# Two blocks' fields sent ahead by two queues, and VectorE's help in block 0

**Trace summary.** One profiled execution on the slowest core, in us unless ns is written; L12 is line 12 of the kernel. 1 busy time (PEld: TensorE's weight loads), 2 busy tenths in 40 slices (PEclk: granted clock), 3 DMA queues, 4 the chain that ended last, 5 costly groups with the idle time before them and its releaser, 6 DMA issues.

```text
span 1745.3 us, 32809 instructions
## 1 busy us (share of the span) xinstructions
PE 1651.5 (95%) x7080; PEld 1321.4 (76%) x7080; DVE 1531.1 (88%) x4742; ACT 1365.3 (78%) x4502; POOL 1333.7 (76%) x1036
## 2 busy tenths in 40 slices
PE   0299999999999999999999999999999999999998
PEld 0268788887887788788877888888888878888863
DVE  1249999999999999999989999999999999899884
ACT  1298888888888888888868888888888888888850
POOL 7688888888887888888878888878888876666530
PEclk9999999999999999999999999999999999999999
DMA  3467666776676667767756766776677666766430
GB/s 105 138 146 162 156 139 156 159 161 133 155 161 156 132 155 163 159 133 158 163 119 157 162 136 154 160 160 133 157 162 160 134 154 154 162 130 156 85 73 0
DMA packets 131701, 248.76 MB, mean 143 GB/s; under 512 B 24129, under 2 KB 53057, under 8 KB 131426
## 3 DMA queue, kind: packets, MB, share of 16 engines
q0 software_dynamic: 45056, 138.44, 43.5%
q1 hardware_dynamic: 86498, 109.02, 19.9%
HBM read 100.57 MB, written 12.59 MB: 65 GB/s over the span
## 4 chain that ended last, share of the span: by engine, by line
PE 91%; DVE 2%; POOL 2%; issue 1%; ACT 1%; DMA 1%; SPq 0%; DVEq 0%; ACTq 0%
PE bank L591 30%; PE bank L592 29%; PE bank L593 29%; POOL rows L236 2%; DVE chain L483 1%; ACT work L349 1%; PE bank L667 1%; PE bank L611 1%; DVE run L517 1%; DVE run L543 0%; PE bank L659 0%; PE bank L657 0%; PE bank L658 0%; DMA base<-turned 0%; POOL pair_lo L248 0%
## 5 line engine op out<-in xcount | busy, mean ns | idle before, releaser
L349 ACT ACTIVATE work<-bank,x_rows 128x128 f32<-128x128 f32 x4096 | 1150.0, 389 | 250.4 <-PE bank L593 243.3
L483 DVE SCALAR_TENSOR_TENSOR chain<-bank,x_rows,chain 128x128 f32<-128x128 f32 x3072 | 850.1, 342 | 56.1 <-PE bank L593 47.4
L591 PE MATMUL bank<-w_h,cur_h 128*128 128x512 f32 x2048 | 807.9, 394 | 13.4 <-DVE chain L483 10.1
L592 PE MATMUL bank<-w_h,cur_l 128*128 128x512 f32 x2048 | 798.8, 390 | 0.0
L593 PE MATMUL bank<-w_l,cur_h 128*128 128x512 f32 x2048 | 798.5, 390 | 0.0
L591 PEld LDWEIGHTS bank<-w_h,cur_h 128*128 128x128 f32 x2048 | 384.9, 188 | 126.3 <-DVE chain L483 38.8
L593 PEld LDWEIGHTS bank<-w_l,cur_h 128*128 128x128 f32 x2048 | 385.0, 188 | 81.2
L592 PEld LDWEIGHTS bank<-w_h,cur_l 128*128 128x128 f32 x2048 | 385.3, 188 | 76.0
L262 POOL TENSOR_TENSOR scaled_sum<-work 128x512 f32<-128x512 f32 x256 | 341.1, 1332 | 72.8 <-ACT work L349 64.5
L248 POOL TENSOR_TENSOR pair_lo<-pair_z,pair_hi 128x1024 fp32r<-128x1024 f32 x128 | 328.9, 2570 | 63.6 <-ACT pair_hi L328 36.9
L483 DVE SCALAR_TENSOR_TENSOR chain<-bank,x_rows,scaled_sum 128x128 f32<-128x128 f32 x1024 | 286.1, 342 | 62.6 <-PE bank L593 58.0
(11 more groups left out here) (54 smaller groups left out, 590.0 us busy)
## 6 DMA issues: line engine op xcount, KB each, us to landing
work<-work POOLq DMA_DIRECT2D x256, 512.0 KB, 4.9
rot<-turned SPq DMA_DIRECT2D x256, 256.0 KB, 4.7
base<-turned SPq DMA_DIRECT2D x64, 256.0 KB, 4.6
turned<-columns SPq DMA_DIRECT2D x256, 32.0 KB
last_hl<-turned SPq DMA_DIRECT2D x128, 64.0 KB, 4.3
rows<-tbl,ids_now POOLq DMA_INDIRECT x256, 4.3
turned<-columns SPq DMA_DIRECT2D x256, 16.0 KB
work<-w SPq DMA_DIRECT2D x1, 2048.0 KB, 9.3
```

Of the source, the lines that this page charges most:

```text
L349: mul = act.activation(scaled[:, d, g, N * j:N * j + N], bank[:, U_SCALED[q], N * j:N * j + N], ACT.Copy, scale=x_rows[:, r % 8, f, d:d + 1])
L483: dve.scalar_tensor_tensor(chain[:, d, j, :], bank[:, U_CHAINED[GROUPS * d + g], N * j:N * j + N], x_rows[:, slot % 8, GROUP * (GROUPS + g ...
L591: pe.matmul(acc, wh, hi, start=start, stop=False)
L592: pe.matmul(acc, wl, hi, start=False, stop=False)
```

**Old kernel.**

| | before |
|---|---|
| time, median of 3 (lowest to highest) | 1744.23 us (1743.28 to 1744.66) |
| the profiled execution's own time | 1748.27 us |
| its span | 1745.3 us |
| busy share of the span: TensorE, VectorE, ScalarE, GpSimd | 95%, 88%, 78%, 76% |
| TensorE's share of the chain that ended last | 91% |
| TensorE's waits for GpSimd's `pair_lo` | 75.6 us in 2 waits, the longest 69.5 us |
| TensorE's waits for ScalarE's multiplications into `work` | 2.8 us in 5 |
| TensorE's waits for VectorE's `chain` | 10.1 us in 9 |
| one ScalarE multiplication into `work`, 128x128 | 389 ns, 4,096 of them |
| one VectorE `chain` operation, 128x128 | 342 ns, 3,072 of them |
| one GpSimd `pair_lo`, 128x1024 | 2570 ns |
| one ScalarE `pair_hi`, 128x1024 | 1075 ns |
| window 85 to 98 us | TensorE 10.52 us busy in 37 matmuls, DMA share 0.80 |
| window 111 to 124 us | TensorE 13.00 us busy in 59 matmuls, DMA share 0.60 |

**Computes.**

```python
e = jnp.stack([tbl_0[ids[:, 0]], ..., tbl_31[ids[:, 31]]], axis=1)       # 1024 x 32 fields x 32
def _cin_forward(inputs, filters):
    x0 = inputs
    prev = inputs
    outs = []
    for W in filters:                                                    # 32*32 -> 128, 32*128 -> 128
        z = jnp.einsum('bhd,bmd->bhmd', x0, prev)
        b, h, m, d = z.shape
        z = z.reshape(b, h * m, d)
        cur = jnp.einsum('bpd,pn->bnd', z, W[0])
        cur = jax.nn.relu(cur)
        prev = cur
        outs.append(cur)
    result = jnp.concatenate(outs, axis=1)
    return jnp.sum(result, axis=-1)
h = jnp.concatenate([z, dense_ctx], axis=1)
h = jnp.maximum(h @ W_top1 + b_top1, 0.0)
h = jnp.maximum(h @ W_top2 + b_top2, 0.0)
y = h @ W_top3
```

**Modification.**

- VectorE's `w2_l` moves from before the steps to the end of step -3.
- Block 0's transpose is cut in two. The fields' half is made as soon as the gathers are in; the half of the products of far fields (`fifth`) follows when these are made, and is written later.
- SyncE's queue writes half of what blocks 0 and 1 need and ScalarE's queue the copies; ScalarE's queue also reads `base` for block 0. Block 1 is transposed into `halves`, which is unused then, so that it waits for no write of block 0. Each of the four `rot` reads gets its own semaphore.
- `pair_lo` of blocks 0, 1 and 2 is made by VectorE. In step -2 GpSimd leaves its four gathers out and makes them up in step -1, behind `cur_l` of block 0.
- TensorE makes the pairs of block 1 in step 0, at places 4 to 7, no longer ahead of the scaled groups of block 0.
- In block 0 VectorE multiplies the odd scaled groups, ScalarE the even ones.

```diff
+FIRST_PAIRS = (4, 5, 6, 7, 7)
+FIRST_BASE = {(-1, 3): 1, (0, 6): 2, (1, 0): 3}
+FIRST_ACT = {"cur_1": 8, "cur_high_1": 8, "pair_high_2": (9, 10)}
+FIRST_MULTIPLY = (6, 6, 6, 6)
+FIRST_CUR_LOW = {-1: 1, 0: 6}
...
+            def first_block():
+
+                sp.wait_ge(columns_made, 1)
+                for n in range(4):
+                    quadrant = slice(F * n, F * n + F)
+                    sp.dma_start(rows_from(0, P * n, 0, 1, P), columns[quadrant, 0, :]).then_inc(turned_out, 16)
+                sp.wait_ge(turned_out, 128)
+                read_rot(0)
+                sp.wait_ge(fifth_turned, 1)
+                for n in range(4):
+                    quadrant = slice(F * n, F * n + F)
+                    sp.dma_start(rows_from(0, 2 * F * COLS + P * n, 0, 1, P), columns[quadrant, 1, :]
+                                 ).then_inc(fifth_out, 16)
+                write_columns(1)
+                sp.wait_ge(fifth_out, 64)
+                read_last(0)
+                read_columns(1)
...
-                if has(i, inner, 2):
+                if has(i, inner, 2) and not (isinstance(i, int) and i < 1):
                     pool.wait_ge(pair_hi_ready, 2 * (i + 2) + g + 1)
...
+                            if not inner and i == -2:
+                                continue
+                            if not inner and i == -1:
+                                gather(4 * group - 4 + n, parity)
                             gather(4 * group + n, parity)
...
+            def write_copies(k):
+
+                act.wait_ge(columns_made, k + 1)
+                for n in range(4):
+                    act.dma_start(rows_from(k, F * COLS + P * n, 0, 1, P),
+                                  columns_of(k)[F * n:F * n + F, 0, :]).then_inc(turned_out, 16)
...
+                first = not inner and i == 0
+                if not has(i, inner, 0) or (first and q % 2):
                     return
...
+                    if not inner and i == 0 and q == 0:
+                        pair_high(-1, False, 0)
+                        pair_high(-1, False, 1)
+                    if not inner and i == -4 and q == 0:
+                        write_copies(0)
+                    if not inner and i == -4 and q == 13:
+                        act.wait_ge(turned_out, 128)
+                        act.dma_start(base[:], rows_from(0, 0, 0, 4, COLS)).then_inc(base_in, 16)
+                    if not inner and i == -3 and q == 0:
+                        write_copies(1)
...
+            def first_pair_low(k, g):
+
+                dve.wait_ge(pair_hi_ready, 2 * k + g + 1)
+                dve.tensor_tensor(pair_lo[:, 2 * g:2 * g + 2, :], pair_z[:, 2 * g:2 * g + 2, :],
+                                  pair_hi[:, 2 * g:2 * g + 2, :].bitcast(F32), ALU.subtract).then_inc(pair_lo_ready[g], 1)
+
+            def first_scale(q):
+
+                d, g = q // GROUPS, q % GROUPS
+                if q == 1:
+                    dve.wait_ge(w2_lo, 2)
+                    dve.wait_ge(w1_ready, 2)
+                    dve.wait_ge(x_rows_ready, 1)
+                dve.wait_ge(u_scaled_made, q + 1)
+                for j in range(GROUP):
+                    f = GROUP * g + j
+                    mul = dve.tensor_scalar(scaled[:, d, g, N * j:N * j + N], bank[:, U_SCALED[q], N * j:N * j + N],
+                                            x_rows[:, 0, f, d:d + 1], None, ALU.mult)
+                mul.then_inc(first_scaled, 1)
+
+            def first_turn(h, signal):
+
+                dve.transpose(columns[:, h, :].rearrange("p (d b) -> p d b", d=DQ),
+                              rows[:, 0, F * h:F * h + F, 0:DQ].rearrange("p f d -> p d f")).then_inc(signal, 1)
...
+                    if not inner and i == -4 and q == 0:
+                        dve.wait_ge(gathered[0], 16 * F)
+                        first_turn(0, columns_made)
+                    if not inner and i == -3 and q == 15:
+                        w2_low()
+                    if not inner and i in (-2, -1, 0) and q in (8, 9):
+                        first_pair_low(i + 2, q - 8)
+                    if not inner and i == 0 and q % 2:
+                        first_scale(q)
...
-                        if q == PE_AT["pairs_2"][a]:
+                        if not inner and i == 0 and q == FIRST_PAIRS[a]:
+                            pair_products(i - 1, inner, a, r - 1)
+                        if q == PE_AT["pairs_2"][a] and not (not inner and i == -1):
                             pair_products(i, inner, a, r)
```

More of the change, by code:

```diff
@@ L138, in build_program @@
         columns_made, turned_out, x_rows_ready = sem("columns_made"), sem("turned_out"), sem("x_rows_ready")
-        base_in, rot_in, last_in, base_ready = sem("base_in"), [sem("rot_even_in"), sem("rot_odd_in")], [sem("last_even_in"), sem("last_odd_in")], sem("base_ready")
+        fifth_turned, fifth_out = sem("fifth_turned"), sem("fifth_out")
+        base_in, rot_in, last_in, base_ready = sem("base_in"), [[sem(f"rot{a}_{p}_in") for a in range(4)] for p in ("even", "odd")], [sem("last_even_in"), sem("last_odd_in")], sem("base_ready")
         paired = sem("paired")
@@ L146, in build_program @@
         u_scaled_made, u_chained_made = sem("u_scaled_made"), sem("u_chained_made")
+        first_scaled = sem("first_scaled")
         group_scaled, scaled_summed = sem("group_scaled"), sem("scaled_summed")
@@ L157, in build_program, with columns_of, rows_from @@
         block = ctx.enter_context(nc.Block())
+        second_columns = halves[:, 0, :, :]
+        def columns_of(k):
+            return second_columns if k == 1 else columns[:]
+        def rows_from(slot, first, step, copies, count):
+            return bass.AP(turned.tensor, slot * TURNED * COLS + first,
+                           [[COLS, F], [step, copies], [1, count]])
         def has(i, inner, ahead):
@@ L187, in _ @@
             sp.dma_start(ident[:], identity).then_inc(ident_in, 16)
-            def rows_from(slot, first, step, copies, count):
-                return bass.AP(turned.tensor, slot * TURNED * COLS + first,
-                               [[COLS, F], [step, copies], [1, count]])
             def write_columns(k):
@@ L198, in write_columns @@
                     quadrant = slice(F * n, F * n + F)
-                    sp.dma_start(rows_from(k % 4, P * n, 2 * F * COLS, 2, P), columns[quadrant, :, :]
+                    sp.dma_start(rows_from(k % 4, P * n, 2 * F * COLS, 2, P), columns_of(k)[quadrant, :, :]
                                  ).then_inc(turned_out, 16)
+                    if k == 1:
+                        continue
                     sp.dma_start(rows_from(k % 4, F * COLS + P * n, 0, 1, P), columns[quadrant, 0, :]
@@ L207, in read_columns, with read_rot, read_last @@
                 wait_count(sp, paired, 4 * (k - 1))
+                read_rot(k)
+                wait_count(sp, pair_used, 3 * (k - 1))
+                read_last(k)
+                wait_count(sp, base_ready, k)
+                sp.dma_start(base[:], rows_from(k % 4, 0, 0, 4, COLS)).then_inc(base_in, 16)
+            def read_rot(k):
                 for a in range(4):
-                    sp.dma_start(rot[:, k % 2, a, :], rows_from(k % 4, 4 * a * COLS, COLS, 4, COLS)).then_inc(rot_in[k % 2], 16)
-                wait_count(sp, pair_used, 3 * (k - 1))
+                    sp.dma_start(rot[:, k % 2, a, :], rows_from(k % 4, 4 * a * COLS, COLS, 4, COLS)
+                                 ).then_inc(rot_in[k % 2][a], 16)
+            def read_last(k):
                 for n in range(2):
@@ L213, in read_columns @@
                                  rows_from(k % 4, 2 * F * COLS, 0, 1, COLS)).then_inc(last_in[k % 2], 16)
-                wait_count(sp, base_ready, k)
-                sp.dma_start(base[:], rows_from(k % 4, 0, 0, 4, COLS)).then_inc(base_in, 16)
-            for k in range(BLOCKS):
+            def first_block():
[14 more added lines that the diff above has]
+                read_columns(1)
+            first_block()
+            for k in range(2, BLOCKS):
                 write_columns(k)
@@ L283, in step @@
                             pool.wait_ge(group_scaled, GROUPS * (DQ * k + d % DQ + 1))
+                            if isinstance(k, int) and k == 0:
+                                pool.wait_ge(first_scaled, GROUPS // 2 * (d % DQ + 1))
                         if has(i, inner, 0 if d >= 2 else -1):
@@ L290, in step @@
                             pair_low(i, inner, g)
-                    if q == POOL_AT["cur_low_1"] and has(i, inner, 1):
+                    if q == (POOL_AT["cur_low_1"] if inner else FIRST_CUR_LOW.get(i, POOL_AT["cur_low_1"])) and has(i, inner, 1):
                         pool.wait_ge(cur_hi_ready, i + 2)
@@ L329, in pair_high, with copy_base @@
                                    ACT.Copy).then_inc(pair_hi_ready, 1)
+            def copy_base(k):
+                act.wait_ge(base_in, 16 * (k + 1))
+                wait_count(act, paired, 4 * k)
```

(60 more changed lines are left out.)

**Effect.** Change in run time: -0.42%.

The changed kernel takes 1736.99 us (median of 6 runs, 1736.04 to 1739.25), the kernel before 1744.45 us beside it (6 runs). The ratio is 0.9958, 95% interval [0.9947, 0.9968]: 7.5 us faster, where 13 us were forecast. The profiled execution took 1736.04 us, its span is 1733.9 us.

The account below looks back on a forecast made before the run. TensorE's gapless matmuls from block 1 on were taken as the bound, so only the start counts: block 0 near 68 plus step 0 of 25 us puts block 1 at 93, against 105.8, about 13 us sooner: 1731.5 us, between 1725 and 1738.

Parts of the forecast that it names:

- Gathers: Start-up: two gathers take 1.96 us beside VectorE's w2_l, 0.95 otherwise; with w2_l moved the gathers end about 2 us earlier.
- Writes and reads on two queues: Start-up: four DMAs per queue, not eight, and base read at once; first write to copy of base about 8 us, before 13.3.
- First pair at about 60 and block 0 near 68 us: Start-up: first pair at about 60, before 69.54; block 0's scaled groups near 68, 17 us earlier, ahead of block 1's pairs.
- I put step 0 at 25 us: Step from block 0's scaled groups to block 1, before 20.4 us: put at 25 us, so block 1 starts at 93.
- 3 us for 13 more matmuls: Step 0: it now also holds 13 matmuls, claimed to give back 3 us.
- a wait of some 4 us: Step 0: VectorE's first odd group must follow block 1's low parts, at about 73; TensorE stands some 4 us before group 4.
- behind ScalarE's pair_hi of block 2: Step 0, after the group 4 wait: VectorE waits again for ScalarE's pair_hi of block 2; no size given.
- all of an earlier block 1 come off the end: From block 1 on: TensorE's matmuls follow without a gap, so whatever block 1 starts earlier comes off the end, about 13 us.
- The way to the other side: VectorE's ordered waits for ScalarE stretch step 0 beyond 38 us, late gathers hold GpSimd's sums: some 1749 us; slower 0.03.

**Why the forecast had the side and the range, and too large a gain.**

Forecast were 1731.5 us, 13 us of gain, between 1725 and 1738; measured were 1736.99 us, 7.5 us of gain. The main cause of the outcome: block 1, from which on the work is unchanged, starts 9.3 us earlier in the profiled execution (96.49 against 105.83 us; 6.9 us in a second one), the net of 19.8 us won up to block 0 and 10.4 us lost in a longer step 0. That the time follows the start of block 1 is shown by six kernels:

| kernel | block 1 earlier, us | time shorter, us |
|---|---|---|
| before, with w2_l moved behind the gathers | 3.0 | 2.5 |
| changed, with all writes and reads on one queue | 5.4 | 3.4 |
| changed | 9.3 | 7.5 |
| changed, with the old step 0 behind the new start | 11.4 | 8.0 |
| changed, with VectorE making two groups ahead of two low parts | 14.6 | 14.3 |
| changed, with ScalarE making all groups of block 0 | 14.9 | 15.7 |

The result lies in the stated range, and part of that is luck. Up to block 0 the change won 2.3 us more than forecast, and that covered part of the 5.8 us by which step 0 was longer than forecast; without it the time would have been some 1739 us, outside the range (an estimate, 1736.99 and 2.3).

- Gathers. Said was that w2_l, the low part of layer 2's weights, which VectorE makes, slows two gathers, and that moving it is worth about 2 us. With that move alone in the kernel before, the gathers beside it took 0.95 us and not 1.96, and the time fell by 2.5 us (ratio 0.9987, interval [0.9977, 0.9997]). Right.
- Writes and reads on two queues. Said were about 8 us from the first write to DRAM to the copy of base, 13.3 before; the trace has 7.55. With all of it on one queue again, the first pair came at 61.33 us, not 57.43, and the kernel took 1741.55 us against 1737.12. Right, and the stretch from the first write to the copy of base, 5.8 us shorter, is the largest share of the 12.1 us by which the first pair comes earlier.
- First pair at about 60 and block 0 near 68 us: 57.43 and 65.67. Right in kind, 2.5 us too careful.
- The failed step is the term "I put step 0 at 25 us", the step from block 0's first scaled group to block 1's. Its own parts don't add up to it: 20.4 us before, 3 us for 13 more matmuls and a wait of some 4 us make 27.4 us, and no reason is given for less. It measured 30.8 us, and 33.2 in a second execution. The waits in it were foreseen: VectorE behind the low parts of block 1 (TensorE stood 2.7 us before group 4, forecast 4) and behind ScalarE's pair_hi of block 2 (3.8 us). Two things were left out. A third wait of 1.7 us lies between them, for a group that VectorE makes behind its products of block 2. And the clock: behind waits 21 matmul intervals ran at 1.2 GHz, a loss of 4.2 us, where step 0 of the kernel before ran at 2.4 GHz throughout and lost nothing by it. Of the 10.4 us more than before some 3 are the 13 matmuls, 4.2 the clock, 5.5 the longer waits, and some 2 come back where TensorE no longer waits for ScalarE group by group.
- That the longest wait comes from VectorE's order was shown by letting it make groups 9 and 11 ahead of the two low parts of block 2: the wait of 3.8 us and its slow stretch were gone, step 0 took 25.5 us, the kernel 1731.98 us. That the whole of VectorE's help is a loss was shown by giving ScalarE all groups of block 0: step 0 took 24.1 us and the kernel 1730.59 us (ratio 0.9905). And with the old step 0 behind the new start the kernel took 1738.33 us (ratio 0.9954), so the new step 0 (the pairs of block 1 moved into it, VectorE's groups) adds nothing that can be measured. Without VectorE's groups the rest of it is worth 7.7 us of time (1738.33 against 1730.59); block 1 starts 3.6 us earlier by it, and 2.9 us more come off in later steps of the profiled executions, where the cause stays open.
- The forecast let all of an earlier block 1 come off the end, because TensorE's matmuls follow each other without a gap from there on. They don't quite: before, TensorE waits there for VectorE's `chain` 10.1 us in 9 waits, the longest 3.3 us, and after the change 6.8 us in 8.
- The way to the other side, a step 0 beyond 38 us with GpSimd's sums held up by the late gathers, didn't come: no wait of TensorE for GpSimd's sums or of ScalarE on them appears in step 0.

What stays open is the rest between the start of block 1 and the time, up to 3.4 us (11.4 us earlier, 8.0 us shorter, with the old step 0 behind the new start). Some later steps take 24.8 us in one kernel and 26.1 in another, the same in both executions of the changed kernel. In the one looked at, the step that ends with pair 24 in the kernel with the old step 0, TensorE's weight loads wait for VectorE's chain, 2.2 us in all against 0.2 in the changed kernel; why the kernels differ there wasn't tried. Part of the rest may be the one profiled execution of the kernel before, 3.8 us slower than its median, against which all starts are read.

**What to carry to other kernels.**

Before an engine is asked to help, put its share into its own order of waits: an instruction that is ready behind one that waits is worth nothing, and here a helper with 1.1 us a group cost 6 to 8 us where the first engine alone kept up. A stall of TensorE is to be priced with the matmuls behind it, which can start 0.43 and not 0.23 us apart for some 3 us. In a start-up chain of small DMAs count issues per queue (0.47 us each here): a second queue was worth 4 us.

**What the runs showed of the hardware.**

The clock can fall after the wait is over. In the changed kernel TensorE took up work at 65.67 and 89.05 us with intervals of the higher level and fell to 1.2 GHz 0.6 and 1.0 us later, in the midst of matmuls; in the second execution the same places began at the lower level at once. The same kernel so lost 4.2 us in one execution and 5.4 in the other. Behind the wait of 1.70 us it didn't fall in either; with ScalarE making all groups it fell 0.8 us behind a wait of 1.33 us, which came shortly behind one of 1.04 us. So a short wait can cost a slow stretch too, and needn't.

VectorE paused inside a group of four equal operations, with nothing in the profile that it waited for. Its timeline in the kernel before with only w2_l moved:

```profile
882.49 0.61 DVE L485 SCALAR_TENSOR_TENSOR chain<-bank,x_rows,scaled_sum 128x128 f32<-128x128 f32 x2 [2.15 <-PE bank L597]
886.83 0.61 DVE L485 SCALAR_TENSOR_TENSOR chain<-bank,x_rows,scaled_sum 128x128 f32<-128x128 f32 x2 [3.72 <-issue]
```

It stands at the first operations of step 32, where VectorE's loop of 16 steps starts its second pass. TensorE then waited 3.3 us and ran at the lower clock, and the step took 29.9 us (31.0 in the kernel before, which pauses 3.5 us there), against 25.6 to 26.0 in the six profiled executions of the five kernels with the new front, none of which has such a pause. What makes it wasn't tried; the place, at a loop's repeat, suggests the supply of instructions, no more.
